# Rows of the q and k stacks interleaved channel by channel

## What was changed

The three copies of a stack change their rows. Before, copy `i` (0, 1, 2) goes to the 32 rows from `32 * i`; after, it goes to the rows `i`, `i + 3`, `i + 6` and so on below 96 (`L.copies` is 3, `L.row` is 96). Channel `d` of copy `i` thus stands at row `3 * d + i`, in q and k alike, in layers 0, 2 and 3. Layer 1 and the rows from 96 on are as they were.

```diff
@@ -780,7 +780,6 @@
                         u, L = step[2], LAYERS[n]
                         g = unit_at(n, 2 * u) if (kind, n) == ("q", 1) else unit_at(n, u)
-                        hd = L.hd
...
@@ -810,7 +809,7 @@
                             if n != 1:
                                 stack = q_of(g) if kind == "q" else k_slot(n, u, step[3])
-                                sp.dma_start(stack[hd * i:hd * (i + 1)].bitcast(F32), part[:, 0:wide_of(step)]
+                                sp.dma_start(stack[i:L.row:L.copies].bitcast(F32), part[:, 0:wide_of(step)]
                                              ).then_inc(split_stacked[part_of(step)], 16)
                                 continue
```

## What the kernel has to compute

```python
x = layer_norm(hidden_states, ln1_w, ln1_b)
q = (x @ q_w + q_b).reshape(B, LQ, H, HD).transpose(0, 2, 1, 3)
k = (encoder_hidden_states @ k_w + k_b).reshape(B, LK, H, HD).transpose(0, 2, 1, 3)
v = (encoder_hidden_states @ v_w + v_b).reshape(B, LK, H, HD).transpose(0, 2, 1, 3)
scores = jnp.einsum('bhqd,bhkd->bhqk', q, k) * scale
scores = jnp.where(mask, scores, mask_value)
attn = jax.nn.softmax(scores, axis=-1)
out = jnp.einsum('bhqk,bhkd->bhqd', attn, v)
out = out.transpose(0, 2, 1, 3).reshape(B, LQ, D)
hidden = out @ cproj_w + cproj_b + residual
# layers 0 and 3 go on with an MLP
```

## Baseline

| | before |
|---|---|
| median of 3 runs | 820.25 us (817.96 to 823.56) |
| the profiled execution's own time | 831.58 us |
| its span, slowest core (core 7) | 829.8 us (cores: 806.0 to 829.8) |
| TensorE busy / VectorE / ScalarE / GpSimd | 85% / 52% / 45% / 20% |
| mean granted TensorE clock, die 0 / die 1 | 0.920 / 0.893 |
| chain that ended last, by engine | PE 58%, DMA 13%, DVE 12%, ACT 7%, issue 6% |
| bytes of all transfers, mean rate | 69.35 MB, 84 GB/s |

### One profiled run, no edit

How to read it: one execution, slowest core, us unless ns; L and a number is a source line. 1 busy time by engine, 2 the same in 40 slices (tenths; PEclk the granted TensorE clock), 3 DMA queues, 4 the chain that set the end, 5 groups by cost and what they waited for, 6 DMA issues and landing times.

```text
span 829.8 us, 10158 instructions; the slowest of 8 cores (806.0 to 829.8 us)
## 1 busy us (share of the span) xinstructions
PE 707.2 (85%) x3648; PEld 451.7 (54%) x3648; DVE 434.4 (52%) x816; ACT 377.3 (45%) x507; POOL 164.8 (20%) x144
## 2 busy tenths in 40 slices
PE   5748999999999968888888886888998589898698
PEld 3536433488888743333332564643356476555597
DVE  3706574257744276576764452665433462662573
ACT  5311364405233317687787343166623214663441
POOL 1413411112110450010231011645101201300100
PEclk9766788877999979899998998799999889999699
DMA  8497500038223521010300146890008955600440
GB/s 230 117 132 129 116 2 2 1 110 229 94 101 105 173 90 52 2 53 7 96 2 2 32 90 118 123 186 7 2 2 142 121 78 159 104 2 1 152 152 26
DMA packets 38479, 69.35 MB, mean 84 GB/s; under 512 B 3358, under 2 KB 6111, under 8 KB 38432
## 3 DMA queue, kind: packets, MB, share of 16 engines
q1 hardware_dynamic: 23120, 38.83, 25.0%
q10 hardware_dynamic: 15312, 29.89, 11.8%
HBM read 40.75 MB, written 0.52 MB: 50 GB/s over the span
## 4 chain that ended last, share of the span: by engine, by line
PE 58%; DMA 13%; DVE 12%; ACT 7%; issue 6%; POOL 2%; SPq 2%; DVEq 0%; ACTq 0%; POOLq 0%
PE bank L963 8%; PE bank L964 7%; PE bank L965 7%; PE score_banks L1112 6%; PE bank L1163 5%; PE bank L1081 5%; PE bank L1165 4%; ACT pt L1316 3%; DMA ks<-part_full 3%; PE bank L1142 3%; PE score_banks L1205 3%; PE score_banks L1206 3%; PE score_banks L1204 3%; DMA w<-in_o 3%; DMA qs<-nm_lo 2%
## 5 line engine op out<-in xcount | busy, mean ns | idle before, releaser
L1316 ACT ACTIVATE pt<-score_banks 128x1024 f32<-128x1024 f32 x160 | 160.1, 1020 | 93.4 <-PE score_banks L1112 79.1
L1491 DVE TENSOR_REDUCE mcol<-score_banks 128x2 f32<-128x1024 f32 x48 | 57.3, 1224 | 69.5 <-PE score_banks L1071 69.0
L1508 DVE TENSOR_REDUCE mcol<-bank 128x1 f32<-128x512 f32 x96 | 64.7, 686 | 52.8 <-PE bank L1081 51.2
L1278 ACT ACTIVATE w_high<-w 128x512 fp32r<-128x512 f32 (+1 forms) x116 | 67.1, 616 | 49.8 <-DMA w<-in_o 15.7
L890 POOL TENSOR_TENSOR part_full<-part_full,part_high 128x512 fp32r<-128x512 f32 (+1 forms) x33 | 40.2, 1218 | 249.4 <-ACT part_high L1301 249.4
L1505 DVE CUSTOM_DVE_ANT_0 bank<-bank,wide 128x512 f32<-128x512 f32 x108 | 73.5, 708 | 29.1 <-PE bank L1081 28.5
L963 PE MATMUL bank<-x_high,w_high 128*128 128x512 f32 (+1 forms) x208 | 78.0, 375 | 3.3 <-ACT rden L1338 1.9
L964 PE MATMUL bank<-x_high,w_low 128*128 128x512 f32 (+1 forms) x208 | 76.9, 370 | 0.0
L965 PE MATMUL bank<-x_low,w_high 128*128 128x512 f32 (+1 forms) x208 | 76.4, 367 | 0.0
L700 POOL TENSOR_TENSOR w_low<-w,w_high 128x512 fp32r<-128x512 f32 (+1 forms) x48 | 59.0, 1245 | 73.8 <-ACT w_high L1278 73.5
L1163 PE MATMUL bank<-pt,v 128*32 128x512 f32 (+1 forms) x512 | 59.4, 537 | 1.3 <-ACT pt L1316 0.7
(11 more groups left out here) (167 smaller groups left out, 1304.3 us busy)
## 6 DMA issues: line engine op xcount, KB each, us to landing
ks<-part_high SPq DMA_DIRECT2D x36, 256.0 KB, 5.8
w<-in_up ACTq DMA_DIRECT2D x7, 1024.0 KB, 6.5
w<-in_down ACTq DMA_DIRECT2D x6, 1024.0 KB, 5.4
qs<-part_high SPq DMA_DIRECT2D x20, 256.0 KB, 7.2
ks<-part_full SPq DMA_DIRECT2D x18, 256.0 KB, 7.0
w<-in_o ACTq DMA_DIRECT2D x4, 1024.0 KB, 9.1
w<-in_q ACTq DMA_DIRECT2D x3, 1024.0 KB, 5.6
w<-in_v ACTq DMA_DIRECT2D x3, 1024.0 KB, 5.4
```

The source lines that it names most:

```text
L1278: nc.scalar.activation(high_of[SLOT[i]][:, c, 0:width(i)], weight_slot(i)[:, c, :], ACT.Copy).then_inc(w_high_done, 1)
L1316: nc.scalar.activation(pt[:, i % PTB], score_banks[:, 2 * (i % 2):2 * (i % 2) + 2, :], ACT.Exp, scale=L.scale).then_inc(exp_done, 1)
L1508: ins = nc.vector.tensor_reduce(col, bank[:, :], AX.X, ALU.max)
```

## Expected

Bound where the change acts by q and k stack copies: five on the chain, 42.4 us, fall to 18.5, so 23.9 us go; other effects cancel with a little over, 25 us off 820, giving 795 us, range 782 to 810.

## Timing with the edit

Run time went down by 3.1%.

| | before | after |
|---|---|---|
| median of 4 runs | 821.9 us | 796.5 us (795.94 to 796.65) |
| ratio, 95% interval | | 0.9691 [0.9644, 0.9739] |
| the profiled execution's own time | 831.58 us | 796.65 us |
| landing of the changed copies, median, slowest core | 7.0 us | 4.0 us |
| TensorE's wait for them | 25.2 us | 12.5 us |

The change makes the kernel 3.1% faster, 25 us. In some runs the cores of a die have a lower granted clock and the time is longer; the ratios compare only runs without that.

A forecast was written before the change was run, and what follows sets the result against it.

The forecast's parts named there:

- The way to the other side: Layer 1's copies quick from quiet queues; spread rows collide with weight loads, some 2 us longer each, about 832 us; slower 0.03.
- The price of a copy: Interleaved copies in layers 0, 2 and 3 land after 3.7 us each, as layer 1's q stacks do at the median.
- 11.05 - 3.7 = 7.4 us: Start of layer 0: the copy standing 11.05 us on the chain would take 3.7 us.
- one copy on the chain there, 6.75 us: Layer 2: one copy of 6.75 us on the chain, cut to 3.7, 3 us.
- the 25.2 us that TensorE waited for the copies: TensorE's waits for the stack copies, 25.2 us, allow about as much as the 23.9 us taken off the chain.
- this queue: Small maxima rows queue behind shorter copies, so part of the loss comes back; no size given.
- what comes back by the clock and by the queue: TensorE idles less, its clock falls less often, and maxima rows queue behind shorter copies; cancels the losses, a little over.
- what is lost: Part of the gain goes where another releaser stands close behind, a weight load or the vector maxima; no size given.
- 7.4 + 3.0 + 13.5 us by layer: Gain at the chain's copies in layers 0, 2 and 3, at 3.7 us per copy; 23.9 us in all.

## Afterwards

### Why the prediction was right in the sum and wrong in its parts

The prediction said 795 us with a range of 782 to 810, and the kernel took 796.5 us. The main cause of the 25 us is the one forecast: copies that land sooner because they write other rows. Each stack of q or k is written by three transfers of 256 KB (128 KB for layer 3's q) to 32 rows each; with rows in one block of 32 they landed after 7.0 us at the median, with every third row of 96 after 4.0 us, and TensorE's early score products wait for them at the starts of layers 0, 2 and 3. With the interleaved rows in one of these layers alone the kernel became 4.3 us (layer 0), 10.5 us (layer 2) and 12.7 us (layer 3) faster, which adds up to the 25.3 us of the whole change within the intervals.

**Why the copies are quicker.** The rows that a transfer writes set its time; which property of the rows does it is not shown. With two of the copies interleaved by two inside rows 0 to 63 and the third left in rows 64 to 95, they landed after 6.7 us and the kernel stayed at 0.9967 [0.9928, 1.0006] of the time before. So it isn't enough to separate neighbouring rows, or to reach over 64 rows in place of 32. Two readings are left: that the rows of one transfer must lie on both sides of row 64, or that their step must be larger than two. The Trainium skill, SBUF — State Buffer, section "Door 1: The DMA port swizzle", says that bit 6 of the partition number chooses between two sets of DMA ports and that rows 0 to 63 reach no more of them than rows 0 to 31. By that rule, the trace agrees as far as 6.7 us without and 4.0 us with rows on both sides. Other transfers of the same traces do not fit it: layer 1's key copies, 256 KB each into every fourth row of rows 0 to 63 or of rows 64 to 127 (16 rows of 16 KB), lie on one side, and yet in the kernel before the first five landed 0.83 to 0.87 us apart (core 7; medians of 0.84 to 1.09 us on the eight cores) where blocks landed some 2.06 us apart. Each waits some 7 us from issue to landing, so the median landing hides it. These copies take the two sides in turn; whether two of them ran at the same time was not measured, but blocks that took the sides in turn (rows 0 to 31, then 64 to 95) did not gain by it (2.07 us). So neither the side nor the ports are shown to be what counts, and the step is a rival that stays open.

**The way to the other side.** The prediction named as its strongest danger that layer 1's q copies, from which it took its price, were quick only because little else moved then. They were not: put into blocks of 32 rows in the same quiet stretch, their median landing went from 3.3 to 3.8 us on the eight cores to 6.3 to 6.8 us.

**The price of a copy was too low where it counts.** The prediction took 3.7 us, the median of layer 1's q copies, which write every fourth of 128 rows. Those on the chain after the change stand there for 4.86, 6.92, 7.72, 4.33 and 4.24 us. Two things differ: rows 0, 3, 6 and so on below 96 are 22 below row 64 and 10 above, while layer 1's are 16 and 16; and the first of layer 1's copies run when a weight load has ended, while in layer 2 a weight load is issued 0.7 us ahead of the first q copies and landed at 500.82 us, 1.1 us ahead of the first of them. How much each of the two adds was not measured by itself; layer 3's 4.33 and 4.24 us, with no weight load beside them, suggest that the rows add about half a us and that the rest of the 6.92 and 7.72 us is other traffic. For layer 0 the prediction's 11.05 - 3.7 = 7.4 us became 4.3 us when measured alone; the interval, 0.7 to 7.9 us, does not exclude it, but the start of that layer became only 3.4 us shorter.

**Layer 2 was sized at a third of what it gave.** The prediction read one copy on the chain there, 6.75 us, and took 3 us for it; alone it gave 10.5 us (6.8 to 14.1 by the interval). The chain of before held more of the copies than bore their name. The pieces around that copy, the other pieces cut, start us, us, what:

```profile
508.42 1.29 POOL part_full L890
509.71 8.47 issue
518.22 1.28 POOL part_full L890
...
523.88 1.31 POOL part_full L890
525.20 6.75 DMA qs<-part_full
532.00 1.22 PE score_banks L1071 x2
...
547.08 14.16 DMA qs<-nm_lo
```

The 8.47 us of "issue" are a wait for an earlier copy. The timeline of ScalarE shows it, with the idle time before an instruction and its releaser in brackets:

```profile
507.70 0.64 ACT L1301 ACTIVATE part_high<-part_full 128x512 fp32r<-128x512 f32 x1
516.88 0.60 ACT L1291 ACTIVATE part_full<-bank 128x512 f32<-128x512 f32 x1 [8.54 <-DMA qs<-part_full]
```

ScalarE may not fill the buffer again before the copies out of it have landed, and GpSimd waits behind ScalarE. The 14.16 us at the end belong to a maxima row (`nm_lo`) of 8 KB that stands in the sync queue behind the six copies of two stacks; the prediction named this queue and gave it no size. This piece of 12.6 to 14.2 us is on the chain at this place in every kernel whose layer 2 was not interleaved by three, and on none of the three whose layer 2 was.

TensorE's own waits were no measure of the gain either. The prediction checked its sum by the 25.2 us that TensorE waited for the copies; after the change it still waited 12.5 us for them, so these waits gave up 12.7 us, about half of what the kernel won.

**The clock is part of the gain.** TensorE's granted clock falls to the lower of its two levels (1.2 in place of 2.4 GHz) when it has stood idle for the copies. Before, in layer 2, this happened after both waits. The windows of core 7 (us, then busy times of PE, PEld, DVE, ACT and POOL, granted clock, share of DMA and GB/s) are the stretch that ends in the first wait, the one behind it, a stretch at full clock, and the stretch behind the second wait:

```profile
500.00:515.00 15.00, 9.70 (x41) 7.10 (x39) 3.14 (x6) 3.65 (x6) 2.58 (x2) 0.97 0.60 126
515.00:521.00 6.00, 4.16 (x10) 3.29 (x11) 1.99 (x2) 1.23 (x2) 2.70 (x3) 0.50 1.06 155
521.00:531.00 10.00, 7.61 (x33) 5.54 (x31) 8.07 (x9) 2.46 (x4) 8.06 (x7) 1.00 1.04 155
531.00:537.00 6.00, 5.00 (x12) 3.94 (x13) 2.45 (x2) 0.00 (x0) 3.08 (x3) 0.52 0.74 106
```

After (core 3), the second wait is gone, and with it the second fall:

```profile
504.00:511.00 7.00, 6.67 (x16) 5.23 (x17) 3.59 (x3) 1.23 (x2) 3.78 (x3) 0.51 0.82 188
511.00:521.00 10.00, 8.68 (x39) 6.74 (x38) 8.57 (x10) 2.46 (x4) 8.43 (x7) 1.00 0.51 131
521.00:531.00 10.00, 8.26 (x36) 6.00 (x34) 8.60 (x10) 4.21 (x6) 4.26 (x4) 1.00 0.62 157
```

A group of three product matmuls and two score matmuls takes 2.14 us behind a wait and 1.15 us at full clock in the timeline of before (starts at 533.01 and 535.15, and at 538.82 and 539.97), so by an estimate the 6 us at clock 0.52 cost 6 x (1 - 1.15 / 2.14) = 2.8 us beyond the wait itself. By the medians of the cores, the time at the lower clock in the starts of layers 2 and 3 went from 17.1 us each to 6.8 us each, and with layer 2 or layer 3 interleaved alone it fell to 8.5 us in that layer. This came with the shorter waits and is part of their price. The prediction let what comes back by the clock and by the queue cancel against what is lost, with 1.1 us over; by the same factor 10.3 us less at the lower clock are at most 4.8 us in each of layers 2 and 3, an estimate, since this time holds waits too.

**So the sum was right in part by luck: two errors met.** 7.4 + 3.0 + 13.5 us by layer were forecast; 4.3, 10.5 and 12.7 us were measured. The miss in layer 2 is clear of its interval, the one in layer 0 is not. Layer 3, where three copies and the refilling of their buffers follow each other on the chain, came out close.

### What to carry to other kernels

Where a tile of fewer than 128 rows is written by transfers on the path, look at which rows each single transfer writes: every third row of 96 in place of a block of 32 changed the median landing from 7.0 to 4.0 us here at no cost, while every second row below row 64 changed next to nothing (6.7 us). It needs a reader whose order can be permuted alike on both operands. Compare such transfers by the distance of their landings too, since the time from issue to landing holds the wait in the queue. Count what a copy holds up by all who wait for it, the refilled buffer, the small transfers behind it in its queue and the clock after the wait, and not by its own pieces on the chain alone; a large "issue" piece ahead of an instruction of a slow helper engine can be such a wait. To price a change of a transfer, look for a transfer of the same shape elsewhere in the trace, and then ask in what its rows and its surroundings differ.

### What the hardware showed that was not expected

The gap between blocks and spread rows is larger than a factor of two. The table has the transfers' packets of 2,048 bytes, in order of their start, in runs of 64 (half a copy), in layer 1 with its q copies in blocks (core 5) and on every fourth row (core 3), and in layer 3 before (blocks, core 7) and after (every third of 96, core 3):

```
                        64 packets start from .. to (us)   median of one
layer 1, blocks         276.93 .. 277.93                   277 ns
                        277.95 .. 278.96                   278 ns
                        278.98 .. 280.00                   275 ns
                        280.02 .. 281.03                   278 ns
                        281.05 .. 282.06                   276 ns
layer 1, every 4th      277.46 .. 277.79                   86 ns
                        277.80 .. 278.14                   87 ns
                        278.15 .. 278.48                   86 ns
layer 3, blocks         646.75 .. 647.77                   283 ns
                        647.78 .. 648.82                   286 ns
                        648.83 .. 649.84                   279 ns
layer 3, every 3rd      626.57 .. 626.91                   85 ns
                        626.91 .. 627.34                   122 ns
                        627.34 .. 627.89                   153 ns
                        627.89 .. 628.54                   146 ns
```

A copy in a block thus takes about 2.04 us of the sixteen engines (128 packets, two runs of 1.02 us) and one on every fourth of 128 rows 0.68 us, a factor of 3; every third of 96 lies between. The first 64 packets of a series of copies took some 85 ns even in blocks (275.93 to 276.33 us in layer 1), so only the runs behind them tell the rows apart; the 85 ns in the first run of layer 3's every third row are such a start. The landings tell the same: in layer 1 the second copy landed 2.07 us after the first in blocks and 0.68 us after it on every fourth row. The Trainium skill, SBUF — State Buffer, section "Door 1: The DMA port swizzle", gives asymptotes of about 218 GB/s for rows 0 to 31 and 436 GB/s for all 128. The estimate by that page would be a factor of 2; the measured 277 against 86 ns is 3.2, and the measurement decides. By the order of the queue most of the first run and all of the second of the five in blocks are a copy into rows 64 to 95, and they are no quicker than those below row 64. Why a block is slower by more than that factor of 2 was not tried and stays open, as does why every fourth row on one side of row 64 alone (layer 1's key copies, 0.83 to 0.87 us apart) is nearly as quick as every fourth row of all 128.
